# Routed expert slots of two sizes in a cross-attention and mixture-of-experts kernel on one Trainium2 core

### What does this kernel compute?

```python
x = x + xattn(layernorm(x), ctx, ...)      # self attention, cross attention, dense FFN, each with layernorm; 8 x 256 tokens of 256
x = x + ffn(layernorm(x), ...)

def ffn(x, w1s, w2s, w3s, W1, W2, W3, Wg): # HIDDEN 256, INTER 1024, 8 experts
    def geglu(x, w1, w2, w3):
        return gelu(x @ w1, approximate=False) * (x @ w2) @ w3
    xf = x.reshape(-1, C)                  # 2048 tokens
    shared = geglu(xf, w1s, w2s, w3s)
    idx = argmax(xf @ Wg, axis=-1)         # one expert for each token
    for e in range(8):
        final = final + where((idx == e)[:, None], geglu(xf, W1[e], W2[e], W3[e]), 0.0)
    return (shared + final).reshape(B, T, C)
```

### What does the change do?

There are seven slots of 256 tokens ("P") and nine of 128 ("S"), in the order SPSPSPSPSPSPSPSS: 16 steps and 16 weight loads instead of 15, for 23 tiles of 128 tokens instead of 30. The routing gives each expert pairs of tiles while there are slots of 256 left, and its other tiles to slots of 128, by more small operations on VectorE and GpSimd. In a slot of 128 the first two products swap their operands: the tokens are loaded into TensorE and 512 columns of weights move past them (`up_single`). The hidden rows then lie with tokens on partitions, so they are gated in SBUF and turned by four transposes for each half (`turn_gated`) before the third product (`down_single`), whose second half runs in the step behind. The weights still come in three transfers; their pieces are split in the order in which halves of the matrices are used, ten high parts of each load on ScalarE and two on VectorE, the low parts by turns on VectorE and GpSimd.

```diff
-SLOT = 256
-SLOTS = T // SLOT + E - 1
 TT = T // P
+TILES = (T + E * (P - 1)) // P
+TWOS = (TILES - E) // 2
+ONES = TILES - 2 * TWOS
+SLOTS = TWOS + ONES
+ZEROINGS = len(range(0, TILES, 6))
+ORDER = "SPSPSPSPSPSPSPSS"
...
-WPIECES = 12
+HALVES = 6
+WPIECES = 2 * HALVES
+ACT_PIECES = WPIECES - 2
+RAW_OF_HALF = (0, 1, 0, 1, 2, 2)
...
+def is_single(step):
+    kind, k = kind_of(step)
+    return kind == "routed" and ORDER[k] == "S"
...
+def chunks_of(step):
+    return 2 if is_single(step) else HP
...
-        ps_u, ps_v, ps_d, ps_x, ps_l = ps_pj, ps_s, (ps_pv, ps_aux), ps_t[0], ps_t[1]
+        ps_u, ps_v, ps_d, ps_x, ps_l, ps_g = ps_pj, ps_s, (ps_pv, ps_aux), ps_t[0], ps_t[1], ps_t[1]
...
         def weight_piece(load, n):
-            k, cols = n // 4, slice(n % 4 * 512, (n % 4 + 1) * 512)
+            half = n // 2
+            if half < 4:
+                k, q = half % 2, n % 2 * 2 + half // 2
+            else:
+                k, q = 2, n - 8
+            cols = slice(q * 512, (q + 1) * 512)
             hi, lo = WB[(load + 1) % 2][k]
-            return k, raw[k][:, cols], hi[:, cols], lo[:, cols]
+            return raw[k][:, cols], hi[:, cols], lo[:, cols]
+        def weights_free(eng, load, n):
+            last = DENSE + FRONT + load - 2
+            if n < 8 and load >= 1:
+                eng.wait_ge(v_done, FIRST_CHUNK[last + 1] - HP * DENSE)
+            elif load >= 1:
+                eng.wait_ge(down_done, last + 1)
+            else:
+                eng.wait_ge(down_done, DENSE)
+        def half_split(eng, load, half):
+            eng.wait_ge(w_lo_dve, HALVES * load + half + 1)
+            eng.wait_ge(w_lo_pool, HALVES * load + half + 1)
...
-            def load_raw(load):
+            def load_raw(load, ks):
                 if load < SLOTS:
-                    e = sp.value_load(slot_expert[0:1, load:load + 1], min_val=0, max_val=E - 1)
-                for k in range(3):
+                    column = SLOT_TABLE[load][0]
+                    e = sp.value_load(slot_expert[0:1, column:column + 1], min_val=0, max_val=E - 1)
+                for k in ks:
+                    half = LAST_HALF[k]
+                    if load >= 1:
+                        sp.wait_ge(w_lo_dve, HALVES * (load - 1) + half + 1)
+                        sp.sem_inc(sp_gate, 1)
+                        sp.wait_ge(w_lo_pool, HALVES * (load - 1) + half + 1)
+                        sp.sem_inc(sp_gate, 1)
...
@@ -473,8 +558,10 @@
             sp.dma_start(wg_raw[:, :, :], ffn("Wg").rearrange("(c p) e -> p c e", p=P)).then_inc(wg_in, 16)
...
+            def weight_lo(load, n):
+                src, hi, lo = weight_piece(load, n)
+                if n < ACT_PIECES:
+                    pool.wait_ge(w_hi, ACT_PIECES * load + n + 1)
+                else:
+                    pool.wait_ge(w_hi_dve, 2 * load + n - ACT_PIECES + 1)
+                pool.tensor_tensor(lo, src, hi.bitcast(F32), ALU.subtract).then_inc(w_lo_pool, 1)
...
@@ -733,6 +838,9 @@
             count_tiles()
             place()
             scatter()
+            for load in range(SLOTS + 1):
+                for n in range(1, WPIECES, 2):
+                    weight_lo(load, n)
...
+            def up_single(bank, w, j):
+                for c in range(KC):
+                    at = c * FF + j * 512
+                    last = product(pe, bank[:, :], tuple(t[:, c, 0:P] for t in XQ[0]), tuple(t[:, at:at + 512] for t in w),
+                                   c == 0, c == KC - 1)
+                return last
...
-                if f >= 2:
-                    pe.wait_ge(gt_lo, e - 1)
-                up(ps_v[f % 2], w2, j).then_inc(v_done, 1)
...
+            def turn_gated(step, j):
+                e = FIRST_CHUNK[step] + j
+                f = e - HP * DENSE
+                n = FIRST_SINGLE[step] + j
+                pe.wait_ge(a_ready, f + 1)
+                if n == 0:
+                    pe.wait_ge(counts_ready, 1)
+                elif j == 0:
+                    pe.wait_ge(gt_lo, FIRST_CHUNK[last_single(step)] + 2)
+                else:
+                    pe.wait_ge(gt_lo, e)
+                for m in range(4):
+                    last = pe.transpose(ps_g[:, m * P:(m + 1) * P], G[:, f % 2, m * P:(m + 1) * P], ident[:, :])
+                last.then_inc(tr_done, 1)
+            def down_single(step, j):
+                bank = ps_d[step % 2]
+                load = load_of_step(step)
+                if j == 0:
+                    pe.wait_ge(y_done, step - 1)
+                half_split(pe, load, 4 + j)
+                pe.wait_ge(gt_lo, FIRST_CHUNK[step] + j + 1)
+                w = WB[(load + 1) % 2][2]
+                for m in range(4 * j, 4 * j + 4):
+                    at = m % 4 * P
+                    last = product(pe, bank[:, 0:D], tuple(gt_of_single(part, j)[:, at:at + P] for part in range(2)),
+                                   tuple(x[:, m * D:(m + 1) * D] for x in w), m == 0, m == FC - 1)
+                if j == 1:
+                    last.then_inc(down_done, 1)
...
             for step in range(1, STEPS):
+                after_single = is_single(step - 1)
+                if is_single(step):
+                    up_glu(step, 0)
+                    up_gate(step, 0)
+                    if after_single:
+                        down_single(step - 1, 1)
+                    up_glu(step, 1)
+                    turn_gated(step, 0)
+                    up_gate(step, 1)
+                    transpose_step(step + 1)
+                    down_single(step, 0)
+                    turn_gated(step, 1)
+                    continue
                 for j in range(HP):
                     if step < DENSE:
                         up_dense(step, j)
                     else:
                         up_glu(step, j)
+                        up_gate(step, j)
+                        if j == 0 and after_single:
+                            down_single(step - 1, 1)
                     if j == 1 and 2 <= step <= DENSE:
                         transpose_normed(step - 2)
                     if j == 3 and 2 <= step <= DENSE:
@@ -1132,28 +1313,36 @@
...
+            def hi_single(step, j):
+                act.wait_ge(tr_done, FIRST_SINGLE[step] + j + 1)
+                act.activation(gt_of_single(0, j), ps_g[:, :], ACT.Copy).then_inc(gt_hi, 1)
...
             def weight_hi(load, ns):
                 for n in ns:
-                    k, src, hi, lo = weight_piece(load, n)
-                    if n == 0:
-                        act.wait_ge(down_done, DENSE + FRONT + load - 1)
-                    if n % 4 == 0:
-                        act.wait_ge(raw_in[k], 16 * (load + 1))
+                    src, hi, lo = weight_piece(load, n)
+                    if n in (0, 8):
+                        weights_free(act, load, n)
+                    if n % 2 == 0:
+                        act.wait_ge(raw_in[RAW_OF_HALF[n // 2]], 16 * (load + 1))
                     act.activation(hi, src, ACT.Copy).then_inc(w_hi, 1)
...
+                if is_single(step):
+                    gelu_glu(step, 0)
+                    weight_hi(load, (0, 1, 2, 3))
+                    gelu_glu(step, 1)
+                    hi_single(step, 0)
+                    weight_hi(load, (4, 5))
+                    hi_of_x(("x", step + 1))
+                    weight_hi(load, (6, 7))
+                    hi_single(step, 1)
+                    weight_hi(load, (8, 9))
+                    continue
...
+            def lo_single(step, j):
+                dve.wait_ge(gt_hi, FIRST_CHUNK[step] + j + 1)
+                dve.tensor_tensor(gt_of_single(1, j), ps_g[:, :], gt_of_single(0, j).bitcast(F32), ALU.subtract).then_inc(gt_lo, 1)
...
+            def weight_hi(load):
+                weights_free(dve, load, ACT_PIECES)
+                dve.wait_ge(raw_in[RAW_OF_HALF[ACT_PIECES // 2]], 16 * (load + 1))
+                for n in range(ACT_PIECES, WPIECES):
+                    src, hi, lo = weight_piece(load, n)
+                    dve.tensor_copy(hi, src).then_inc(w_hi_dve, 1)
             def weight_lo(load, n):
-                k, src, hi, lo = weight_piece(load, n)
-                dve.wait_ge(w_hi, WPIECES * load + n + 1)
-                dve.tensor_tensor(lo, src, hi.bitcast(F32), ALU.subtract).then_inc((w_lo_even, w_lo_odd)[n % 2], 1)
+                src, hi, lo = weight_piece(load, n)
+                if n < ACT_PIECES:
+                    dve.wait_ge(w_hi, ACT_PIECES * load + n + 1)
+                else:
+                    dve.wait_ge(w_hi_dve, 2 * load + n - ACT_PIECES + 1)
+                dve.tensor_tensor(lo, src, hi.bitcast(F32), ALU.subtract).then_inc(w_lo_dve, 1)
...
+                count = scan[0][:, PAD + TT - 1, :].unsqueeze(2).to_broadcast([P, E, TT])
+                link(dve.tensor_tensor(steps[:, :, :], count, step_no[:, :, :], ALU.is_gt))
+                link(dve.tensor_reduce(tiles[:, :], steps[:, :, :], AX.X, ALU.add))
```

(189 more changed lines are left out.)

91 lines of the change are left out of this document (45 added, 46 removed).

### What did one profiled run look like?

The page is one execution under the profiler, slowest core; times in us unless marked ns, Lnnn a source line. Parts: engine busy times, 40 slices in busy tenths (PEclk is TensorE's granted clock), DMA queues, the critical chain, the costliest instruction groups (busy, mean ns, idle before and its releaser), DMA issues.

```text
span 1342.0 us, 32381 instructions
## 1 busy us (share of the span) xinstructions
PE 1300.5 (97%) x11109; PEld 1244.9 (93%) x11109; DVE 1004.5 (75%) x2738; ACT 884.7 (66%) x2276; POOL 621.7 (46%) x1043
## 2 busy tenths in 40 slices
PE   7899999999999999999999989999899999999978
PEld 5899999999999999999999979999799999999968
DVE  6898888888899888888888964543267777777724
ACT  5788888888888888888888754432156666566512
POOL 5766665665788565565556878661400000000040
PEclk9999999999999999999999999999799999999979
DMA  6060000000000040000001010100436565656321
GB/s 180 2 256 17 18 2 17 18 17 2 25 26 2 26 177 15 16 26 25 2 25 33 10 41 32 41 1 12 163 103 216 190 205 192 220 191 210 111 71 56
DMA packets 65184, 100.26 MB, mean 75 GB/s; under 512 B 4736, under 2 KB 53504, under 8 KB 65024
## 3 DMA queue, kind: packets, MB, share of 16 engines
q1 hardware_dynamic: 63488, 94.00, 21.1%
q0 software_dynamic: 1536, 4.20, 0.9%
HBM read 81.93 MB, written 16.25 MB: 73 GB/s over the span
## 4 chain that ended last, share of the span: by engine, by line
PE 81%; DVE 7%; ACT 5%; issue 4%; POOL 2%; another core or an unknown queue 1%; DMA 0%; DVEq 0%; ACTq 0%; POOLq 0%
PE ps_pj L47 9%; PE ps_pj L48 9%; PE ps_pj L49 9%; PE ps_t L818 7%; PE ps_s L808 7%; PE ps_pv L831 7%; PE ps_s L47 5%; PE ps_s L49 4%; PE ps_aux L47 4%; PE ps_aux L49 4%; PE ps_aux L48 4%; PE ps_s L48 4%; ACT probs L1060 3%; PE ps_pv L47 2%; PE ps_pv L49 2%
## 5 line engine op out<-in xcount | busy, mean ns | idle before, releaser
L557 POOL TENSOR_SCALAR probs<-probs,inv 128x256 f32<-128x256 f32 x512 | 235.6, 479 | 225.8 <-DVE inv L1277 225.1
L1060 ACT ACTIVATE probs<-scores,nb 128x256 f32<-128x256 f32 x512 | 253.7, 497 | 19.4 <-DVE nb L1267 18.8
L1267 DVE CUSTOM_DVE_ANT_0 scores<-ps_s,maskf 128x256 f32<-128x256 f32 x512 | 186.8, 420 | 51.6 <-PE ps_s L808 49.4
L1067 ACT ACTIVATE probs_t_hi<-ps_t 128x512 fp32r<-128x512 f32 x256 | 150.6, 589 | 105.8 <-PE ps_t L818 105.8
L1139 ACT ACTIVATE gelu<-ps_pj 128x512 f32<-128x512 f32 x92 | 55.0, 598 | 203.6 <-PE ps_pj L49 179.3
L1281 DVE TENSOR_TENSOR probs_t_lo<-ps_t,probs_t_hi 128x512 fp32r<-128x512 f32 x256 | 172.8, 675 | 0.8 <-ACT probs_t_hi L1067 0.7
L1331 DVE TENSOR_TENSOR ps_s<-ps_s,gelu 128x512 f32<-128x512 f32 x92 | 64.3, 699 | 136.8 <-PE ps_s L49 120.3
L685 POOL DMA_INDIRECT found<-slot_out,position x16 | 15.2, 948 | 319.5 <-DMA slot_out<-hin 314.9
L47 PE MATMUL ps_pj<-xq_hi,wq_lo 128*128 128x256 f32 x448 | 137.8, 308 | 4.3 <-POOL wk_lo L604 4.2
L818 PE MATMUL ps_t<-ident,probs 128*128 128x128 f32 x1024 | 140.0, 279 | 0.6 <-POOL probs L557 0.6
L831 PE MATMUL ps_pv<-probs_t_lo,v_stack 128*128 128x256 f32 x512 | 130.3, 287 | 0.7 <-issue 0.7
(11 more groups left out here) (229 smaller groups left out, 4681.4 us busy)
## 6 DMA issues: line engine op xcount, KB each, us to landing
raw<-in_L_ffn_W SPq DMA_DIRECT2D x45, 1024.0 KB
slot_rows<-hin SPq DMA_DIRECT2D x5, 768.0 KB, 7.2
xin<-slot_rows SPq DMA_DIRECT2D x15, 256.0 KB, 6.2
slot_out<-hin SPq DMA_DIRECT2D x15, 256.0 KB, 6.1
rows<-in_x SPq DMA_DIRECT2D x8, 256.0 KB, 2.7
after_self<-rows SPq DMA_DIRECT2D x8, 256.0 KB, 2.1
rows<-after_self SPq DMA_DIRECT2D x8, 256.0 KB, 2.7
cin<-in_ctx SPq DMA_DIRECT2D x8, 256.0 KB, 3.0
```

Source lines behind the costliest of these rows:

```text
L557: last = pool.tensor_scalar(PR[:, h, t, :], PR[:, h, t, :], inv[:, h, t:t + 1], 1.0, ALU.mult, ALU.mult)
L1060: last = act.activation(PR[:, h, t, :], SM[:, h, t, :], ACT.Exp, bias=nb[:, h, t:t + 1], scale=-1.0, accum_out=sums[:, h, t:t + 1])
L1067: act.activation(flat(PT[0][:, i % 2, h, :, :]), ps_t[h][:, :], ACT.Copy).then_inc(t_hi, 1)
L1267: last = dve.tensor_tensor_reduce(SM[:, h, t, :], ps_s[h][:, t * S:(t + 1) * S], maskf[:, i // PAIRS % 2, :], -SCALE, -LOWEST, ALU.add, AL ...
```

### How long did it take before?

| | us |
|---|---|
| median of 3 runs | 1344.49 (1342.88 to 1344.55) |
| the profiled execution: its time | 1343.7 |
| the profiled execution: span in the profile | 1342.0 |
| PE (TensorE matmul) busy | 1300.5 (97%) |
| DVE (VectorE) busy | 1004.5 (75%) |
| ACT (ScalarE) busy | 884.7 (66%) |
| POOL (GpSimd) busy | 621.7 (46%) |
| mean granted TensorE clock | 0.987 |

### What did the forecast say?

The prediction took TensorE to bound the routed steps: 53 us less work, minus 18 for waits (about 16) and a later last store (2), gives 35 us less. It forecast 1308 us, range 1290 to 1332.

### What happened to the run time?

Change in run time: -3.1%.

The kernel takes 1301.71 us (median of 8 runs, 1300.82 to 1304.2) where it took 1343.44 (1342.31 to 1344.55 in as many runs beside them): 0.9693 of the time, 95% interval 0.9682 to 0.9704, 41.7 us less. The span in the profile falls from 1342.0 to 1300.0 us.

The account below looks back on a forecast made before the run.

Parts of the forecast that it names:

- 53 us of TensorE's work: Routed steps: fifteen slots of 18.3 us, 274.5 us, become seven of 18.3 and nine of 10.4, 221.7 us.
- The size of a small step: TensorE in a slot of 128: 5.8 us and 2.9 us of matmuls and 1.7 us of transposes, 10.4 us.
- The eleven transposes: TensorE in a slot of 128: about 11 transposes of 0.15 us, 1.7 us.
- The waits: Small routed steps: 1.5 to 2 us of waits in each, about 16 us, since each must still feed a whole load.
- four engines close to one limit: Small step: ScalarE about 8.6 us, VectorE near 8.7, GpSimd 7.7, transfers 10.3, all close under 10.4.
- eleven operations of 0.65 us on VectorE: Small step: eleven or so VectorE operations of 0.65 us, put at near 8.7 us.
- ScalarE's pieces: Small step: ten pieces of 0.58 us, within about 8.6 us of ScalarE work.
- six pieces taken off VectorE: Small step: GpSimd has six pieces of 1.29 us, 7.7 us.
- The other side: Small steps: transfer and split in series, 10.3 + 8.6 = 18.9 us each; 24 us more, 1368 us; slower given 0.07.
- The end: End of the routed steps: 2 us for the later last store ahead of the gather.

### Why was the prediction right?

The prediction, 35 us less, has the direction and most of the size; 41.7 us were measured. Its sum was 53 us of TensorE's work less 16 of waits and 2 at the end; measured in the profile were 58.8, 13.2 and 3.6, which leaves 42.0.

- **The main cause.** TensorE bounds the routed steps, and nine of sixteen now hold about half its work: its busy time there fell from 273.33 to 214.57 us, and the routed steps from 273.8 to 228.2. With the nine small slots computed at full width, all else as changed, the kernel took 1366.15 us, 64 more than the change and 21 more than the kernel before. That shows the cause by itself.
- **The size of a small step** was put at 10.4 us of TensorE work and is about 9.6. Two terms were loose. A matmul of 512 columns was taken at twice 0.12 us and starts 0.23 us after the one before, some 0.3 us less over 24 of them. The eleven transposes were taken at 0.15 us each, 1.7 in all, while four of them take 0.35 us, so twelve take about 1.1. So TensorE's work in the routed steps fell by 58.8 us and not by 53, of which 1.4 moved to the step behind them with half of the last third product. The forecast counted matmuls of 512 columns and did not say that the swap of operands was needed for it: with the weights as loaded operand and 128 token columns, matmuls started 0.11 us apart against 0.12 for 256, a small step took 14.4 us, and the kernel 1329.68.
- The Trainium skill, "TensorE: Matmul & The Clock Gate", section "LDWEIGHTS (loading the stationary operand)", gives the time of a weight load in ns as its columns divided by 1.2, whatever its rows; for 128 columns that is an estimated 107 ns. By that, a matmul of 128 columns with a fresh load each would be held at the load; the measured 0.11 us agrees, though no run here loads fewer columns, so that the load is what holds it is not shown.
- **The waits** were put at 16 us, 1.5 to 2 for each small step, and measured 13.2 (TensorE's idle time in the routed steps, 13.6 less the 0.4 of before). The sum was near, the reason right only in part, so the nearness is partly luck: the forecast blamed four engines close to one limit and the transfers. In the profile the wait is for VectorE: 8.7 us are one wait of about 1.1 us in each of eight small steps for the low part of the first turned half (gated rows that TensorE transposes ahead of the third product), and 2.3 are the same wait in the ninth. VectorE is late because its weight pieces, the low parts of the split weights, took up to 1.8 us beside GpSimd's, not the 0.65 that was reckoned with. Two figures behind the forecast were off as well: eleven operations of 0.65 us on VectorE are 7.2 us and not 8.7, and the small step has fourteen; and ScalarE's pieces were taken at 0.58 us where the trace of before shows 0.63.
- **GpSimd** was counted as six pieces taken off VectorE. With all low parts on VectorE its pieces came back to 0.68 us, TensorE's wait for the turned half fell from 8.7 to 2.9 us, and the kernel took 1300.61 us, no different from the 1301.71 of the change. In these runs the two engines held each other up where both worked on operands in SBUF, the on-chip memory in which the weight buffers lie. The Trainium skill, "SBUF — State Buffer", section "Who interferes with whom", says that a VectorE instruction with two SBUF inputs contends with a GpSimd instruction that reads SBUF; the trace agrees, with 1.51 and 1.77 us in place of 0.68, while VectorE's operations with one input in PSUM kept 0.68 beside GpSimd.
- **The other side**, transfer and split in series at 18.9 us a small step, did not come: a small and a full step take 29.1 us together, about 10.8 for the small one. But the chain is there. With VectorE's second weight piece moved behind the turned half, and its third behind the next tokens' low part, TensorE's wait for it fell from 8.7 to 3.1 us, the raw buffers came free later, ScalarE's wait for the first matrix rose from 17.9 to 35.1 us, and the kernel took 1310.63 us, 9 more, 5.7 of them in the routed steps (233.8 against 228.2). So the order of the change pays a wait in the small step to start the next transfer early. The price is not forced: with all low parts on VectorE, in the order of the change, both waits were short, 2.9 and 16.4 us.
- **The end** was put at 2 us, for a later last store. The routed steps begin 2.3 us later, which the forecast had no term for, and from their end to the end of the kernel it is 1.3 us longer, 3.6 in all. In the timelines VectorE's slot assignment takes 4.2 us in place of 1.9 (934.5 to 938.7, before 933.9 to 935.8), and TensorE waits 1.9 us behind it where it did not wait before; that is most of the 2.3 us. The 1.3 us are no more than the 1.4 of TensorE's work that moved there, so a cost of the later store is not seen.

What stays open: how much could be had with neither wait. The last two slots, both small, follow on each other and hold the longest of the waits (2.3 us); another order of slots was not tried.

### What carries over to other kernels?

Most of the work taken off the bounding engine comes back, here 45.6 of 58.8 us, if the feeding engines fit under the shorter step; sum them in the smallest step, and allow for each being late in order. When a tile gets small, choose as moving operand the side that stays wide: here 512 columns at 0.23 us against two times 256 at 0.12 cost the same, but 128 at 0.11 cost nearly what 256 do. Count work given to GpSimd as a help for VectorE only where VectorE's own operations show the same duration beside it.

### What did the runs show of the hardware that was not expected?

- VectorE and GpSimd subtractions with both inputs in SBUF slowed each other in a way close to taking turns: 682 ns on VectorE became 1444 in the mean of one group and up to 1.8 us, 1.29 us on GpSimd became up to 1.75, and sixteen contended pieces (23.1 us) cost VectorE more than thirty-two alone (20.6).
- A float32r matmul with a fresh weight load started 0.11 us after the one before at 128 columns, 0.12 at 256 and 0.23 at 512, at a granted clock of 1.00.
- Reordering that cut the visible wait of the bounding engine from 8.7 to 3.1 us made the routed steps 5.7 us longer, since the delayed operations released buffers for transfers.
